# Reordering the opening of a fused attention and feed-forward kernel on eight cores

## The chip, the cores and the metric

The kernel runs on the eight NeuronCores of one Trainium2 chip, the same program on each with its own data. No core talks to another. The time is that of the slowest core, in device microseconds (us). A profiled execution also gives the span of every core, from its first to its last instruction, and the clock that TensorE was granted.

## The reference

For each of 4 sequences of 1024 tokens and 128 channels the kernel computes one transformer layer in float32:

```python
n = layernorm(x)
q, k, v = (einsum('bsd,hed->bhse', n, w) for w in (wq, wk, wv))     # 16 heads of 64
scores = where(causal, -1e9, q @ k.T / 8)
heads = softmax(scores) @ v
x = x + layernorm(concat(heads) @ wo.T)
x = x + layernorm((silu(n2 @ wg.T) * (n2 @ wu.T)) @ wd.T)            # n2 = layernorm(x), 384 hidden
```

## The kernel before, in words

Two cores share a sequence. Each has all 1024 keys (8 tiles of 128) and half of the queries (512 rows, in 4 blocks of 128). To keep float32 accuracy with 16-bit matmuls, each operand is split into a high and a low float16 part, and a product is three matmuls (high by high, low by high, high by low). As a rule ScalarE writes the high part from PSUM and VectorE then writes the low part as the difference.

The opening makes everything that the first two heads need. VectorE takes the statistics of the 8 tiles in two groups of 4 (`stats`, `variance`, which ends in `veps`), GpSimd raises `veps` to the power -0.5 (`make_rstd`), and VectorE normalises each tile (`xn`). TensorE transposes the tiles (`misc("x", 0)` and `("x", 1)`), ScalarE copies them out as `xT_hi`, VectorE as `xT_lo`. Meanwhile GpSimd scales the first weights (`scale_first`), ScalarE casts their high part, and GpSimd subtracts for the low part (`low_first`), for keys (w = 1), queries (0) and values (2). At its very start TensorE runs 22 matmuls on zeros (`WARM_UP`), and between transpositions one filler each (`WARM_BETWEEN`).

After that the work is a list of items, `START` for the opening. TensorE and ScalarE go through it in order, VectorE through its own order `START_DVE`:

- `("kd", h, half)` and `("qd", h, 0)`: keys (two halves of 512) and queries of head 0 and head 1, written straight into the stacked operands `ks`, `qs`. For head 1 ScalarE also leaves a copy (`staged`), from which GpSimd makes the low part (`staged_low`).
- `copy_k`, `copy_q`: VectorE repeats the high rows of a head's keys and queries in the duplicate places that the masked (diagonal) tiles read. `copies_made` counts them.
- `("k", u, half)`, `("q", u, 0)`: keys and queries of a pair of heads, 2u and 2u + 1, which SyncE stacks by DMA.
- `("s", h, c)`: scores of head h for its row maxima, five PSUM banks (c = 0 to 4) in turn in the two halves of `s_ps`. VectorE reduces each one; bank n + 2 waits for the maximum of bank n. Bank 2 of a head (`FIRST_DIAGONAL`) is the first one that needs the duplicate rows.
- `("m", h, 0)`: a transposing product makes one row of the maxima, and ScalarE copies it into the stacked queries. Head h's scores wait for it.
- `("st", h, j)`: the transposed scores of slot j (five slots a head), with two exponentials by ScalarE (`p_f`, `p_hi`) and a subtraction by GpSimd or VectorE (`p_lo`). Slot n waits for the exponentials of slot n - 2.
- `("v", g, i)`: values of four heads. The first one also needs `xv`, which GpSimd makes behind the second weights.
- `("pv", h, i)`: probabilities times values.

After `START`, a loop (`schedule`) interleaves the scores of head h, the maxima eight slots ahead, the pair products and the value products of head h - 1. The tail has output projection, layernorms and feed-forward part. PSUM banks of the opening's items come from `FIRST_BANKS` by their place in the list, and an item waits until the previous user of its bank is read (`same_bank`). GpSimd's order in the opening is written out at the end of its block (L1150 ff.). SyncE issues all loads first, then waits for each pair's results in turn and stacks them.

## Time and profile before

| | |
|---|---|
| median of 3 runs | 165.68 us (165.45 to 168.53) |
| profiled execution | 166.98 us |
| its slowest core's span | 165.2 us (core 6; all cores 162.0 to 165.2) |
| TensorE busy (core 6) | 146.0 us, 88% |
| VectorE, ScalarE, GpSimd busy | 134.3, 126.1, 108.0 us |
| granted clock of TensorE | 0.968 on core 6, 0.992 on core 0 |

A busy share is an average over opening, steady part and tail. Times in a trace count from the start of a core's span. A timeline row gives the start in us, the duration in us, engine, line, operation, output and inputs with shapes, the count, and in brackets how long the engine had idled before it and what ended that. A matmul's duration holds its latency; the next one may start before it ends.

### The profile page before, as it was taken

What the parts mean: (1) busy time and instruction counts of PE and PEld (TensorE: products, weight loads), DVE (VectorE), ACT (ScalarE), POOL (GpSimd) and SP (SyncE); (2) the same over time, 40 slices, a digit from 0 to 9 for tenths busy, and PEclk for the clock granted to TensorE, in tenths of its full rate; (3) what the DMA queues carried; (4) which work ended last, traced back from release to release, by engine and by line L of the source; (5) the groups of instructions that cost most, each with busy time, mean ns of one, the idle gap of its engine ahead of it and who ended that gap; (6) DMA issues with size and microseconds to landing.
All of it is one profiled execution on the core that took longest, in us unless ns stands there. A gap on an engine that the chain in (4) does not pass through costs nothing.

```text
span 165.2 us, 5314 instructions; the slowest of 8 cores (162.0 to 165.2 us)
## 1 busy us (share of the span) xinstructions
PE 146.0 (88%) x2005; PEld 107.6 (65%) x2005; DVE 134.3 (81%) x339; ACT 126.1 (76%) x263; POOL 108.0 (65%) x160
## 2 busy tenths in 40 slices
PE   7869869599999989989996999999999998997930
PEld 2333338268877877879685868877897886763720
DVE  1676899679899798989896989899797755778684
ACT  3225949768999997998897799989998999341720
POOL 0563787886969876995789579967767932024261
PEclk9987999879999999999999999999999999999995
DMA  5899077657763960572084109603920000000001
GB/s 146 176 215 299 29 170 156 165 152 184 165 152 63 223 124 11 131 173 53 4 200 112 43 4 214 139 4 67 236 55 6 0 4 0 4 0 0 4 0 64
DMA packets 12201, 16.30 MB, mean 99 GB/s; under 512 B 1680, under 2 KB 7824, under 8 KB 12176
## 3 DMA queue, kind: packets, MB, share of 16 engines
q1 hardware_dynamic: 11744, 15.77, 40.8%
q8 instruction: 16, 0.26, 0.8%
q10 hardware_dynamic: 432, 0.20, 0.4%
q14 instruction: 9, 0.07, 0.1%
HBM read 5.60 MB, written 0.26 MB: 36 GB/s over the span
## 4 chain that ended last, share of the span: by engine, by line
PE 49%; DVE 15%; ACT 12%; issue 8%; DMA 8%; POOL 3%; SPq 3%; ACTq 0%; DVEq 0%; POOLq 0%
PE st_ps L657 6%; DMA ks_all<-k_lo 5%; PE s_ps L634 5%; PE st_ps L659 4%; ACT p_hi L866 4%; PE o_ps L693 4%; PE o_ps L689 4%; PE o_ps L690 4%; DVE part_max L992 3%; DMA w_raw<-wq 3%; ACT p_f L863 3%; PE misc_ps L536 2%; PE misc_ps L544 2%; PE misc_ps L543 2%; PE misc_ps L542 2%
## 5 line engine op out<-in xcount | busy, mean ns | idle before, releaser
L1176 POOL TENSOR_TENSOR p_lo<-p_f,p_hi 128x448 f16<-128x448 f32 (+1 forms) x67 | 70.9, 1067 | 23.0 <-ACT p_hi L866 22.5
L992 DVE TENSOR_REDUCE part_max<-s_ps 128x1 f32<-128x512 f32 (+1 forms) x80 | 54.1, 684 | 5.2 <-PE s_ps L634 2.8
L863 ACT ACTIVATE p_f<-st_ps 128x448 f32<-128x448 f32 (+1 forms) x80 | 46.1, 577 | 7.7 <-PE st_ps L660 7.0
L866 ACT ACTIVATE p_hi<-st_ps 128x448 f16<-128x448 f32 (+1 forms) x80 | 46.4, 580 | 0.0
L657 PE MATMUL st_ps<-qs_all,ks_all 128*128 128x512 f16 (+7 forms) x128 | 33.2, 287 | 2.2 <-ACT p_hi L866 1.2
L690 PE MATMUL o_ps<-v_ext,p_hi 128*128 128x64 f16 x300 | 32.9, 193 | 0.0
L689 PE MATMUL o_ps<-v_ext,p_hi 128*128 128x65 f16 x300 | 32.9, 193 | 0.0
L693 PE MATMUL o_ps<-v_ext,p_lo 128*128 128x65 f16 x300 | 29.8, 194 | 0.0
L659 PE MATMUL st_ps<-qs_all,ks_all 65*128 65x448 f16 (+6 forms) x112 | 29.4, 276 | 0.0
L689 PEld LDWEIGHTS o_ps<-v_ext,p_hi 128*128 128x128 f16 x300 | 27.8, 98 | 1.6
L690 PEld LDWEIGHTS o_ps<-v_ext,p_hi 128*128 128x128 f16 x300 | 26.1, 97 | 1.8
L634 PE MATMUL s_ps<-ks_all,qs_all 128*128 128x512 f16 (+1 forms) x64 | 20.8, 334 | 3.7 <-issue 2.2
L693 PEld LDWEIGHTS o_ps<-v_ext,p_lo 128*128 128x128 f16 x300 | 24.0, 97 | 0.0
L660 PE MATMUL st_ps<-qs_all,ks_all 128*128 128x64 f16 x128 | 23.6, 194 | 0.0
L660 PEld LDWEIGHTS st_ps<-qs_all,ks_all 128*128 128x128 f16 x128 | 12.6, 99 | 5.4 <-issue 0.2
L1135 POOL TENSOR_TENSOR rstd<-veps,minus_half 128x2 f32<-128x2 f32 (+1 forms) x8 | 6.3, 790 | 14.2 <-DVE veps L934 14.2
L657 PEld LDWEIGHTS st_ps<-qs_all,ks_all 128*128 128x128 f16 x128 | 12.0, 98 | 4.8 <-ACT p_hi L866 2.7
L636 PE MATMUL s_ps<-ks_all,qs_all 128*128 128x128 f16 x128 | 14.9, 220 | 0.0
L1014 DVE TENSOR_TENSOR p_lo<-p_f,p_hi 128x448 f16<-128x448 f32 (+1 forms) x13 | 11.0, 843 | 1.7 <-ACT p_hi L866 1.7
L969 DVE SCALAR_TENSOR_TENSOR v_ext<-misc_ps,v_ext 128x512 f16<-128x512 f32 x14 | 9.6, 686 | 3.1 <-ACT v_ext L851 3.1
L659 PEld LDWEIGHTS st_ps<-qs_all,ks_all 65*128 65x128 f16 x112 | 10.9, 97 | 1.0 <-issue 0.3
L636 PEld LDWEIGHTS s_ps<-ks_all,qs_all 128*128 128x128 f16 x128 | 10.2, 98 | 2.0
(210 smaller groups left out, 338.4 us busy)
## 6 DMA issues: line engine op xcount, KB each, us to landing
ks_all<-k_hi SPq DMA_DIRECT2D x14, 256.0 KB, 3.5
qs_all<-q_hi SPq DMA_DIRECT2D x14, 192.0 KB, 3.7
ks_all<-k_lo SPq DMA_DIRECT2D x14, 128.0 KB, 3.5
qs_all<-aux_q SPq DMA_DIRECT2D x3, 384.0 KB, 6.3
qs_all<-q_hi SPq DMA_DIRECT2D x14, 64.0 KB, 3.8
qs_all<-q_lo SPq DMA_DIRECT2D x14, 64.0 KB, 2.1
ks_all<-aux_k SPq DMA_DIRECT2D x3, 256.0 KB, 7.1
x_sb<-xk SPq DMA_DIRECT2D x2, 256.0 KB, 4.0
```

Source lines behind the costliest of these rows:

```text
L634: last = mm(o[:, 0:full * P], q[:, 0, rows], k[:, 0, t0 * P:(t0 + full) * P], start=True, stop=True)
L636: last = mm(o[:, (t - t0) * P:(t - t0 + 1) * P], q[:, 1 + t % 2, rows], k[:, 1, t * P:(t + 1) * P], start=True, stop=True)
L657: mm(o, k[:, 0, key], q[:, 0, q0:ROWS], start=True, stop=False)
L659: mm(o[:, GROUP:], k[0:HEAD + 1, 1, key], q[0:HEAD + 1, 3, q1:ROWS], start=False, stop=False)
L660: last = mm(o[:, 0:GROUP], k[:, 1, key], q[:, 3, q0:q1], start=False, stop=True)
L689: mm(o, chunk(p_hi, t), value(t)[:, HEAD:2 * HEAD + 1], start=start, stop=False)
L690: mm(o[:, 0:HEAD], chunk(p_hi, t), value(t)[:, 0:HEAD], start=False, stop=False)
L693: return mm(o, chunk(p_lo, t), value(t)[:, HEAD:2 * HEAD + 1], start=False, stop=stop)
L863: nc.scalar.activation(p_f[:, j, 0:SLOT_WIDTH[j]], scored, ACT.Exp)
L866: nc.scalar.activation(slot_part(p_hi, h, j), scored, ACT.Exp).then_inc(exp_done, 1)
L992: nc.vector.tensor_reduce(part_max[:, h % 2, cols], s_ps[:, n % 2, 0:len(parts) * keys].rearrange("p (i k) -> p i k", k=keys), AX_X, ALU.m ...
L1176: gp.tensor_tensor(slot_part(p_lo, h, j), p_f[:, j, 0:SLOT_WIDTH[j]], slot_part(p_hi, h, j), ALU.subtract).then_inc(lo_done["pool"], 1)
```

## The change

Six edits, all in the opening:

1. GpSimd scales only the key weights first, makes their low part, then the first `rstd`. Scaling of the query weights comes behind that, scaling of the value weights behind the normalisations, and the low part of the value weights behind the second key weights. ScalarE's cast for the value weights moves behind head 0's queries.
2. More columns for TensorE's fillers: each has 256 instead of 128 columns, two stand ahead of tile 4's transposition, and two of 512 columns ahead of head 0's keys.
3. VectorE repeats head 0's queries ahead of the first maximum, not behind it.
4. Head 1's duplicate rows are written by two DMAs that SyncE issues; its bank 2 waits for these (`copied_in`).
5. VectorE takes all five maxima of head 1 in a row and the values' low parts behind them.
6. In the list of TensorE and ScalarE the value products 1 to 3 move one place later, and head 1's row of maxima goes ahead of the last of them. By their places that row now uses bank 5 and the last value product bank 0.

```diff
@@ -111,7 +111,8 @@
 FIRST_WEIGHTS = [1, 0, 2]
 
 WARM_UP = 22
-WARM_BETWEEN = {(0, 1): 1, (0, 2): 1, (0, 3): 1, (1, 1): 1, (1, 2): 1, (1, 3): 1}
+WARM_BETWEEN = {(0, 1): 1, (0, 2): 1, (0, 3): 1, (1, 0): 2, (1, 1): 1, (1, 2): 1, (1, 3): 1}
+WARM_KEYS = 2
 KEEP_WARM = (23, 4, 1)
 POOL_H = 4
 K_BUFS = 3
@@ -133,16 +134,16 @@
     + misc_items(("qd", 1, 0)) + [("s", 0, 0), ("s", 0, 1)] + misc_items(("k", 1, 0)) + [("s", 0, 2)]
     + misc_items(("k", 1, 1)) + [("s", 0, 3)] + misc_items(("q", 1, 0)) + [("s", 0, 4)] + misc_items(("m", 0, 0))
     + [("s", 1, 0), ("s", 1, 1), ("st", 0, 0)] + misc_items(("v", 0, 0)) + [("st", 0, 1), ("s", 1, 2)]
-    + misc_items(("v", 0, 1)) + [("st", 0, 2), ("s", 1, 3)] + misc_items(("v", 0, 2)) + [("st", 0, 3), ("s", 1, 4)]
-    + misc_items(("v", 0, 3)) + [("st", 0, 4)] + misc_items(("m", 1, 0))
+    + [("st", 0, 2), ("s", 1, 3)] + misc_items(("v", 0, 1)) + [("st", 0, 3), ("s", 1, 4)]
+    + misc_items(("v", 0, 2)) + [("st", 0, 4)] + misc_items(("m", 1, 0), ("v", 0, 3))
 )
 
 START_DVE = (
     misc_items(("x", 0, 0), ("x", 1, 0), ("kd", 0, 0), ("kd", 0, 1)) + [("copy_k", 0, 0)] + misc_items(("qd", 0, 0))
-    + [("s", 0, 0), ("copy_q", 0, 0), ("s", 0, 1), ("s", 0, 2), ("s", 0, 3), ("s", 0, 4)]
-    + misc_items(("k", 1, 0), ("k", 1, 1), ("q", 1, 0)) + [("s", 1, 0), ("copy_k", 1, 0), ("copy_q", 1, 0), ("s", 1, 1)]
-    + misc_items(("v", 0, 0)) + [("s", 1, 2)] + misc_items(("v", 0, 1)) + [("s", 1, 3)] + misc_items(("v", 0, 2))
-    + [("s", 1, 4)] + misc_items(("v", 0, 3), ("kd", 1, 0), ("kd", 1, 1), ("qd", 1, 0), ("m", 0, 0), ("m", 1, 0))
+    + [("copy_q", 0, 0), ("s", 0, 0), ("s", 0, 1), ("s", 0, 2), ("s", 0, 3), ("s", 0, 4)]
+    + misc_items(("k", 1, 0), ("k", 1, 1), ("q", 1, 0)) + [("s", 1, c) for c in range(NM)]
+    + misc_items(("v", 0, 0), ("v", 0, 1), ("v", 0, 2), ("v", 0, 3))
+    + misc_items(("kd", 1, 0), ("kd", 1, 1), ("qd", 1, 0), ("m", 0, 0), ("m", 1, 0))
     + [("st", 0, j) for j in range(NS)]
 )
 
@@ -336,6 +337,7 @@
         k_stacked = [[sem(f"k_stacked{b}{h}") for h in range(2)] for b in range(K_BUFS)]
         q_lo_stacked = [[sem(f"q_lo_stacked{b}{h}") for h in range(2)] for b in range(K_BUFS)]
         q_stacked = [[sem(f"q_stacked{b}{h}") for h in range(2)] for b in range(K_BUFS)]
+        copied_in = sem("copied_in")
         out_done = sem("out_done")
 
         const_made, ident16_made, ones_made = (
@@ -475,6 +477,12 @@
                 sp.dma_start(w_raw[:, w, 2:, :].rearrange("p u c -> p (u c)"), (wq, wk, wv)[w][:, 2 * P:]
                              ).then_inc(w_in[w], 16)
 
+            sp.wait_ge(misc_hi, misc_at("kd", 1, 1) + 1)
+            sp.dma_start(ks[0][1][0:HEAD, 1, :], ks[0][1][0:HEAD, 0, :]).then_inc(copied_in, 16)
+            sp.wait_ge(misc_hi, misc_at("qd", 1, 0) + 1)
+            sp.dma_start(qs[0][1][0:HEAD, 1:3, :], qs[0][1][0:HEAD, 0, :].unsqueeze(1).to_broadcast([HEAD, 2, ROWS])
+                         ).then_inc(copied_in, 16)
+
             def late_loads(u):
 
                 if u == 1:
@@ -565,7 +573,7 @@
                     for c in range(4):
                         pe.wait_ge(xn_done, u * 4 + c + 1)
                         for _ in range(WARM_BETWEEN.get((u, c), 0)):
-                            mm(s_ps[:, 0, 0:P], zeros[:, 0:P], zeros[:, 0:P], start=True, stop=True)
+                            mm(s_ps[:, 0, 0:2 * P], zeros[:, 0:P], zeros[:, 0:2 * P], start=True, stop=True)
                         last = transposes(bank[:, c * P:(c + 1) * P], [xn[:, u * 4 + c, :]])
                 elif kind == "o":
                     pe.wait_ge(o_done, 2 * u + 2 + half)
@@ -587,6 +595,9 @@
                         for pair in (2 * u, 2 * u + 1) if w == 2 else (u,):
                             if pair > 0 and not twice:
                                 pe.wait_ge(w_lo_done, POOL_ORDER.index((w, pair)) + 1)
+                    if (kind, u, half) == ("kd", 0, 0):
+                        for _ in range(WARM_KEYS):
+                            mm(s_ps[:, 0, :], zeros[:, 0:P], zeros[:, :], start=True, stop=True)
                     if twice and u == 0:
                         pe.wait_ge(misc_lo, lo_count(misc_at("x", 0 if (kind, half) == ("kd", 0) else 1, 0)))
                     w2 = [t[:, w, u, :] for t in ((w_twice_hi, w_twice_lo) if twice else (w_hi, w_lo))]
@@ -626,8 +637,10 @@
                     rows = slice(i * P, (i + 1) * P)
                     full = min(t0 + tiles, 2 * i) - t0
                     o = s_ps[:, n % 2, at:at + tiles * P]
-                    if h < 2 and c == FIRST_DIAGONAL:
-                        pe.wait_ge(copies_made, 2 * (h + 1))
+                    if h == 0 and c == FIRST_DIAGONAL:
+                        pe.wait_ge(copies_made, 2)
+                    if h == 1 and c == FIRST_DIAGONAL:
+                        pe.wait_ge(copied_in, 32)
                     if h < 2 * K_BUFS and c == FIRST_DIAGONAL:
                         pe.wait_ge(spare_in[b], 32)
                     if full > 0:
@@ -819,9 +832,13 @@
             act.wait_ge(const_made, 1)
             nc.scalar.activation(warm[:, :], minus_half[:, :], ACT.Exp)
 
-            for n, w in enumerate(FIRST_WEIGHTS):
-                act.wait_ge(w_scaled, n + 1)
+            def high_first(w):
+
+                act.wait_ge(w_scaled, FIRST_WEIGHTS.index(w) + 1)
                 nc.scalar.copy(first_weights(w_hi, w_twice_hi, w), first_raw(w)).then_inc(w_first_hi, 1)
+
+            high_first(1)
+            high_first(0)
 
             def output_weights(g):
 
@@ -868,6 +885,8 @@
             for item in ITEMS:
                 if item[0] == "misc":
                     misc(*item[1:])
+                    if item[1:] == ("qd", 0, 0):
+                        high_first(2)
                 elif item[0] == "st":
                     if item in OUTPUT_WEIGHTS:
                         output_weights(OUTPUT_WEIGHTS[item])
@@ -1148,15 +1167,14 @@
                                  ALU.subtract).then_inc(w_first_lo, 1)
 
             scale_first(1)
-            scale_first(0)
             low_first(1)
-            scale_first(2)
             pool.wait_ge(const_made, 1)
             make_rstd(0, 4)
-            low_first(0)
+            scale_first(0)
             make_rstd(1, 4)
             pool.wait_ge(xn_done, TILES)
-            low_first(2)
+            low_first(0)
+            scale_first(2)
 
             def weights(w, u):
 
@@ -1188,6 +1206,7 @@
                 weights(w, 1)
 
             second_weights(1)
+            low_first(2)
             second_weights(0)
             pool.wait_ge(const_in, 16)
             gp.tensor_copy(ident16[:, :], ident[:, :]).then_inc(ident16_made, 1)
```

## Rows read from the trace of the kernel before

**Rows 1.** The cores: span and mean granted TensorE clock.

```profile
core 0: 162.8 us, clock 0.992
core 1: 162.0 us, clock 0.983
...
core 6: 165.2 us, clock 0.968
```

**Rows 2.** Windows, core 6: length, busy PE, PEld, DVE, ACT, POOL, clock, DMA.

```profile
12.00:15.00 3.00, 3.00 (x9) 0.95 (x8) 1.39 (x2) 1.29 (x3) 1.87 (x6) 0.57 1.04 236
32.00:35.00 3.00, 3.00 (x11) 1.31 (x10) 1.57 (x3) 1.80 (x4) 2.69 (x7) 0.50 0.94 226
```

**Rows 3.** Timeline of TensorE, core 6.

```profile
1.17 6.46 PE L748 MATMUL s_ps<-zeros 128*128 128x512 f16 x22 [1.17 <-DVE zeros L936]
9.22 0.30 PE L536 MATMUL misc_ps<-ident,xn 128*128 128x128 f32 x1 [1.59 <-DVE xn L948]
...
13.09 0.63 PE L542 MATMUL st_ps<-xT_hi,w_twice_hi 128*128 128x512 f16 x1
...
31.24 0.38 PE L657 MATMUL st_ps<-qs_all,ks_all 128*128 128x512 f16 x1 [0.76 <-ACT qs_all L846]
```

**Rows 4.** Timeline of TensorE, core 1.

```profile
1.17 7.50 PE L748 MATMUL s_ps<-zeros 128*128 128x512 f16 x22 [1.17 <-DVE zeros L936]
9.18 0.30 PE L536 MATMUL misc_ps<-ident,xn 128*128 128x128 f32 x1 [0.51 <-DVE xn L948]
...
12.88 0.39 PE L542 MATMUL st_ps<-xT_hi,w_twice_hi 128*128 128x512 f16 x1 [0.26 <-DVE xT_lo L969]
...
21.26 0.38 PE L579 MATMUL y_ps<-ident,neg_max 128*128 128x128 f16 x4 [1.20 <-issue]
...
29.18 0.38 PE L579 MATMUL misc_ps<-ident,neg_max 128*128 128x128 f16 x4 [0.90 <-DVE neg_max L1005]
30.32 0.38 PE L657 MATMUL st_ps<-qs_all,ks_all 128*128 128x512 f16 x1 [0.76 <-ACT qs_all L846]
```

**Rows 5.** Windows of core 1, steady part.

```profile
80.00:110.00 30.00, 28.58 (x456) 23.23 (x454) 26.62 (x57) 27.26 (x58) 23.96 (x35) 1.00 0.42 99
```

**Rows 6.** Timeline of GpSimd, core 1.

```profile
5.83 0.30 POOL L1141 TENSOR_SCALAR w_raw<-w_raw 128x128 f32<-128x128 f32 x1 [0.78 <-DMA w_raw<-wq]
...
7.29 1.02 POOL L1135 TENSOR_TENSOR rstd<-veps,minus_half 128x4 f32<-128x4 f32 x1
8.28 0.67 POOL L1147 TENSOR_TENSOR w_twice_lo<-w_raw,w_twice_hi 128x256 f16<-128x256 f32 x1
8.91 1.01 POOL L1135 TENSOR_TENSOR rstd<-veps,minus_half 128x4 f32<-128x4 f32 x1
...
21.66 0.43 POOL L1202 TENSOR_TENSOR xv_lo<-xT_lo,key_cols_sb 128x128 f16<-128x128 f16 x1
```

**Rows 7.** Timeline of ScalarE, core 1.

```profile
5.08 0.41 ACT L824 CAST w_twice_hi<-w_raw 128x256 f16<-128x256 f32 x1 [1.45 <-POOL w_raw L1141]
...
24.00 0.61 ACT L851 ACTIVATE v_ext<-misc_ps 128x512 f16<-128x512 f32 x1
...
29.60 0.58 ACT L846 CAST qs_all<-misc_ps 1x512 f16<-1x512 f32 x1
```

**Rows 8.** Timeline of VectorE, core 1.

```profile
7.10 0.25 DVE L934 TENSOR_SCALAR veps<-mv 128x4 f32<-128x4 f32 x1
...
31.17 1.29 DVE L992 TENSOR_REDUCE part_max<-s_ps 128x1 f32<-128x512 f32 x2 [1.01 <-PE s_ps L634]
```

**Rows 9.** Line L948, core 1: min/median/max ns, first and last start.

```profile
L948 DVE TENSOR_SCALAR xn<-x_sb,mv,rstd x8: 335/338/682, 8.3 to 10.7; 128x128 f32<-128x128 f32 x8
```

**Rows 10.** Costliest groups, the page: busy, mean ns, idle before.

```profile
L969 DVE SCALAR_TENSOR_TENSOR v_ext<-misc_ps,v_ext 128x512 f16<-128x512 f32 x14 | 9.6, 686 | 3.1 <-ACT v_ext L851 3.1
```

**Rows 11.** DMA issues, core 6, 0 to 45 us: KB, median us to landing.

```profile
ks_all<-k_hi SPq DMA_DIRECT2D x4, 256.0 KB, 3.5
...
w_raw<-wv SPq DMA_DIRECT2D x1, 384.0 KB, 9.2
```

## The prediction

> **What bounds the kernel now.** I read the cores first. The eight cores do the same work, yet spans run from 162.0 to 165.2 us, and the slowest core has the lowest granted clock [rows 1]. The time is that of the slowest core, so its lost clock is part of what a change to the opening can win. The windows show where it is lost: on core 6 TensorE was granted 0.57 of its clock from 12 to 15 us and 0.50 from 32 to 35, which are stretches at the lower of its two levels, 1.2 instead of 2.4 GHz [rows 2]. Core 1 had neither drop; its 0.983 comes from the tail alone. The same two matmuls stand at 13.09 and 31.24 us on core 6 [rows 3] and at 12.88 and 30.32 on core 1 [rows 4]. Core 1 is therefore the clean clock for the arithmetic, and core 6 shows the price of the drops: 0.92 us by head 1's first scores, 3.2 us by the end [rows 1], so 2.3 us for the second drop and what followed it.
>
> Before each drop TensorE had idled. On core 6 its last warm-up matmul ended at 7.63 us, and it then idled 1.59 us [rows 3]. Ahead of the second drop it idled 0.90 us until head 1's maxima were done and 0.76 us until ScalarE had copied the row of maxima (the same idle times on core 1 [rows 4]).
>
> In the steady part, 80 to 110 us, TensorE is busy 28.58 of 30 us, ScalarE 27.26 and VectorE 26.62 [rows 5]. TensorE bounds it, and the work left is fixed, so what the opening gains is carried to the end unless something right behind the opening takes it back.
>
> **The change, step by step, on core 1.** T is the start of the matmuls of the second half of head 0's keys, 12.88 us now [rows 4].
>
> 1. Deviations. GpSimd now goes scaling, scaling, low part, scaling, then the first `rstd` at 7.29 us, a low part, the second `rstd` at 8.91 [rows 6]. New: ScalarE's high part ends at 5.08 + 0.41 = 5.49 [rows 7], low part 0.67, first `rstd` 1.02, scaling 0.30, second `rstd` 1.01: 7.2 and about 8.45. VectorE's `veps` for tiles 4 to 7 ends at 7.35 [rows 8]; its eight normalisations now start at 8.3, the last at 10.7, with a longest of 682 ns against a median of 338 [rows 9]. They can start at 7.35, and the second four at 8.45, so the last ends near 9.6 instead of 11.07.
>  The long one is the first, while GpSimd's 0.67 us low part runs [rows 6]; three others ran at 0.34 us within the second `rstd`, so I charge nothing for the `rstd` that now lies beside them. The Trainium skill, SBUF — State Buffer, section "Who interferes with whom", has GpSimd and a two-port VectorE instruction lock each other out for a whole instruction; by that alone the second `rstd`, which now starts with the first normalisation, could hold back the other three of tiles 0 to 3, up to 1.0 us. By that, the trace agrees for the low part and not for `rstd` (rival E).
>
> 2. Warm-up matmuls. The 22 at the start end at 8.67 us on core 1 and at 7.63 on core 6 [rows 3, 4]. That end was hidden behind 9.18, the first transposition; now it is the bound on core 1, so the first transposition moves only to 8.6, by 0.6. Six fillers gain 128 columns, and two of 256 are new: at 2.4 GHz 0.32 + 0.21 us. These 1280 columns more beside eight transpositions make TensorE, not VectorE, the pace there: I put the last transposition's end at 10.4. Two fillers of 512 columns ahead of the keys cost 0.43, to 10.83; VectorE's low part of the first four tiles, which the keys need anyway, is done at about 10.8, so they cost nothing there.
>  The second four's high part (0.60) and low part (0.69 [rows 10]) follow 10.4 with two handovers: T becomes 11.8. Gain 1.1 us. On core 6, whose warm-up ends early, T goes from 13.09 to about 11.0.
>
> 3. Copies for head 0 ahead of its first maximum. VectorE waits for that maximum's matmuls anyway, and `copy_q` fits into that wait. TensorE no longer waits with the third bank, and its chain of keys, queries and maxima runs on. The transposing matmuls of maxima `m` of head 0 stand at 21.26, T + 8.4 [rows 4]; new about T + 7.9. ScalarE's cast for the values' weights, half the size of the one of 0.41 [rows 7], about 0.3, now lies behind head 0's queries; head 1's three staged results come 0.3 later, and GpSimd, which must first do the postponed low part and the second query weights, starts on their three subtractions (about 1.2 each) at T + 4.3 and ends at T + 7.9, just as head 1's first maxima want them. It masks the first values at T + 9.8 (now 22.09, T + 9.2 [rows 6]); TensorE's first value matmuls stay at about T + 9.9. Cost of these: nothing, with 0.1 to 0.3 us of cover left.
>
> 4. Head 1's copies by DMA. VectorE loses two short copies. SyncE issues at T + 4.3 = 16.1 and T + 5.6 = 17.4. The wait for head 1's key results stands ahead of nothing else in its queue but the stacking for heads 2 and 3, which is awaited from T + 7 on: two issues of 0.6 are over by then. The transfer is not in the trace: 3.5 us is the nearest row (also within the core's own memory, and larger), 9.2 us the farthest (weights during the opening's load) [rows 11]. I take 3.5: landed at 20.9, asked for by the third bank of head 1 at T + 11 = 22.8.
>
> 5. Maxima ahead of values' low parts. TensorE and ScalarE take the values' second to fourth products one place later, the fourth behind head 1's row of maxima; that one reuses the PSUM bank of the first and so waits for its low part, about T + 15.0, which nothing urgent follows until the row is copied. Head 1's fifth maximum is done at T + 14.4 instead of T + 16.1. Then ScalarE is the bound. It goes without pause from the first values' copy at 24.00 to the row of maxima at 29.60, 5.6 us [rows 7]; one of four value copies (0.48) now stands behind it, and it starts 0.4 earlier against T: the row comes at T + 15.85 instead of T + 16.7, and head 1's first scores at T + 16.5 instead of T + 17.4 [rows 4]. Gain 0.9.
>  But four low parts of the values and one split now follow the maxima on VectorE, the last behind ScalarE's late fourth copy. They end at about T + 18.1. VectorE now idles 1.01 us until head 2's first maximum at 31.17 = T + 18.3 [rows 8]; that idle time pays for them, and the maximum gains only 0.2, later ones 0.4 to 0.6 (TensorE stalls once for the third bank). I take 0.4 of the 0.9.
>
> Sum on a clean core: 1.1 + 0.4 = 1.5 us. Core 1 goes to 160.5. Core 0, clean at 162.8 [rows 1] with later data, goes to 161.2, and is the slowest if no clock drops. For both old drops the idle time shrinks: 1.59 to about 0.5 at most, and 0.90 + 0.76 to pieces of 0.4, 0.3 and 0.8 with work between. So 165.2 becomes 161.2: 4.0 us, and the profiled execution's 166.98 us (1.8 outside the span) 163.0. The median of the runs is 165.68, 1.30 under it. If that is a cost of profiling, the median becomes 161.7; if those runs merely lost less clock, 163.0. **I take 162.5.**
>
> **Rivals.** (A) The forecast, 0.45: 161.4 to 163.4.
> (B) A new clock drop, 0.27. Behind head 0's last maximum TensorE will idle about 1.4 us (T + 6.5 to 7.9), work 0.6, idle 0.5, work 0.4, idle 0.4. That is more than the 0.90 + 0.76 that preceded core 6's second drop. Against it: the same place idles 1.20 now [rows 4], and no core dropped there. Price 0.9 to 2.3 us by [rows 1, 3, 4], the lower end more likely since ScalarE has the bound there: 163.5 (162.7 to 165). The Trainium skill, TensorE: Matmul & The Clock Gate, "What's actually happening", calls the monitor's window free-running, so that the same code drops on one core and not on another; cores 1 and 6 agree.
> (C) VectorE takes the head-1 gain back and, with TensorE bound by the fillers on the cores whose warm-up ends late, T gains only 0.6: 0.13, 164.0 (163.3 to 165). For it: on core 1 the new matmuls are nearly all on the path. Against: it cannot undo the loss of the two drops, of which at least the first is bridged.
> (D) Slower: the copies by DMA land late, 0.06. They are queued behind 384 KB loads which took up to 9.2 us [rows 11]; landing at 26.6 the third bank waits 3.8 us, TensorE drops its clock as after 1.6 us of idle now, another 1.2: 162.5 + 5.0 = 167.5. It costs from 5.4 us of landing time on, and makes the whole slower from about 8.5. Against: the last load lands near 17.7, just as the second copy is issued.
> (E) The second `rstd` does hold the normalisations back by 1.0, 0.04: on core 1 the warm-up hides all but 0.3 of it, on cores like 6 little, but those have 1 us in hand: 162.9.
> (F) The order gains more than I credit (VectorE's backlog costs nothing, all 0.9 carried, profiling offset whole): 0.05, 161.0.
>
> **Chances.** 2% is 3.3 us, that is 162.4; about what this kernel's measurement can tell. Of A about 0.6 lies below (0.27), of B 0.05, and F 0.05: faster 0.37. Slower by over 2% needs D and a bit more, or something unseen: 0.06. Same 0.57. The range 161.2 to 165.0 leaves out D and thin ends.
>
> **What would show it.** First `rstd` near 7.2 and second near 8.45 (step 1); first transposition within 0.1 us of the warm-up's end on late cores (2); T at 11.8, or 11.0 on early ones; head 0's `m` at T + 7.9 (3); both copies landed before T + 10 (4); ScalarE without idle ahead of head 1's row, that row at T + 15.9, VectorE without idle until head 2's first maximum (5); no core under full clock before the tail. Wrong if the clock drops between T + 9 and T + 14 (B), if the third bank of head 1 waits for DMA (D), or if head 2's maxima start later than T + 18.3 (C).

## The result, and the profile after

The changed kernel takes 164.64 us (median of 20 runs) against 166.90 us for the kernel before (20 runs of the same comparison): a ratio of 0.9875, 95% interval 0.985 to 0.990. Some executions, two of the changed kernel's 20 among them, run in a slower state of the chip whatever the kernel, so every ratio here is taken from the fast ones alone. The changed kernel is faster by 1.25%: clear of the measurement's noise, and less than the 2% above which the prediction would have called it faster. Forecast were 162.5 us and a range up to 165.0; the time lies inside the range, 2.1 us above the point. In spans, the sum promised 4.0 us (165.2 to 161.2) and 2.0 arrived.

The three runs shown for the kernel before had a median of 165.68 us; over 20 runs it is 166.90, which is what its profiled execution took (166.98). So these runs show no cost of profiling, and the 1.30 us between profile and median, 0.5 of which I took off, was the scatter of three runs. The profiled execution of the changed kernel took 164.99 us, 1.8 outside its slowest span, as before.

The cores (span and mean granted clock), the answer to [rows 1]; cores 0, 2, 3 and 7 are shown:

```profile
core 0: 162.4 us, clock 0.976
...
core 2: 163.2 us, clock 0.975
core 3: 162.7 us, clock 0.992
...
core 7: 160.2 us, clock 0.985
```

The mean span fell from 163.64 to 162.04 us, the slowest from 165.2 to 163.2. Core 2 has the lowest clock and is the slowest; but core 3 has the highest clock and stands only 0.5 us behind it, while core 7 ends 2.5 us earlier. A lost clock explains little of this spread.

The timeline of GpSimd on core 1, to be held against [rows 6]:

```profile
6.43 1.02 POOL L1154 TENSOR_TENSOR rstd<-veps,minus_half 128x4 f32<-128x4 f32 x1 [0.17 <-DVE veps L953]
7.43 0.30 POOL L1160 TENSOR_SCALAR w_raw<-w_raw 128x128 f32<-128x128 f32 x1
7.84 1.03 POOL L1154 TENSOR_TENSOR rstd<-veps,minus_half 128x4 f32<-128x4 f32 x1
```

The normalisations' line there, as in [rows 9]:

```profile
L967 DVE TENSOR_SCALAR xn<-x_sb,mv,rstd x8: 336/340/348, 7.7 to 9.7; 128x128 f32<-128x128 f32 x8
```

The two `rstd` start 0.9 and 1.1 us earlier, and the eight normalisations run in a row at 0.34 us each: the one of 682 ns is gone. What edit 1 removed was more than two short instructions. In the kernel before, GpSimd could not start `rstd` before it had scaled the value weights, and so it waited for their load. On core 2 `veps` was ready at 5.57 us, and GpSimd's timeline reads:

```profile
7.32 0.30 POOL L1141 TENSOR_SCALAR w_raw<-w_raw 128x128 f32<-128x128 f32 x1 [0.70 <-DMA w_raw<-wv]
7.58 1.02 POOL L1135 TENSOR_TENSOR rstd<-veps,minus_half 128x4 f32<-128x4 f32 x1
```

Over the eight cores the first `rstd` started 0.8 to 2.4 us behind `veps`; in the changed kernel it starts 0.2 us behind it on all eight. But GpSimd on core 1 still waited 0.17 us for VectorE's `veps`, and VectorE's timeline shows why:

```profile
5.83 0.45 DVE L953 TENSOR_SCALAR veps<-mv 128x4 f32<-128x4 f32 x1
6.20 0.86 DVE L943 BATCH_NORM_STATS2 bst<-x_sb 128x6 f32<-128x128 f32 x4
...
7.50 0.25 DVE L953 TENSOR_SCALAR veps<-mv 128x4 f32<-128x4 f32 x1
```

In the kernel before the same `veps` took 0.17 us on core 1. GpSimd's first low part (5.59 to 6.26) now runs beside it and it takes 0.45, on all eight cores 0.42 to 0.45. The second half of the statistics starts 0.3 us later for it.

TensorE of core 1, the answer to [rows 4]:

```profile
1.17 7.79 PE L761 MATMUL s_ps<-zeros 128*128 128x512 f16 x22 [1.17 <-DVE zeros L955]
...
11.14 0.39 PE L550 MATMUL st_ps<-xT_hi,w_twice_hi 128*128 128x512 f16 x1
...
12.13 0.39 PE L550 MATMUL st_ps<-xT_hi,w_twice_hi 128*128 128x512 f16 x1 [0.16 <-DVE xT_lo L988]
...
22.20 0.27 PE L550 MATMUL misc_ps<-w_hi,xv_hi 128*128 128x256 f16 x1 [0.42 <-POOL xv_lo L1221]
...
26.75 0.38 PE L587 MATMUL y_ps<-ident,neg_max 128*128 128x128 f16 x4 [0.20 <-DVE neg_max L1024]
...
28.88 0.38 PE L670 MATMUL st_ps<-qs_all,ks_all 128*128 128x512 f16 x1 [0.79 <-ACT qs_all L863]
```

T, the start of the second half of the keys, is 12.13 instead of 12.88 (0.75 earlier; 1.0 in the mean of the eight cores). Head 1's maxima wait 0.20 us where they waited 0.90, and its first scores stand at T + 16.75 instead of T + 17.44, 0.69 earlier against T. By head 2 that second gain is gone. VectorE's timeline on core 1:

```profile
29.39 0.69 DVE L988 SCALAR_TENSOR_TENSOR v_ext<-misc_ps,v_ext 128x512 f16<-128x512 f32 x1 [0.99 <-ACT v_ext L868]
30.00 0.85 DVE L1033 TENSOR_TENSOR p_lo<-p_f,p_hi 128x448 f16<-128x448 f32 x1
30.78 1.27 DVE L1011 TENSOR_REDUCE part_max<-s_ps 128x1 f32<-128x512 f32 x2
```

ScalarE's copy of head 2's row of maxima, core 1, first in the kernel before:

```profile
37.44 0.58 ACT L846 CAST qs_all<-misc_ps 1x512 f16<-1x512 f32 x1
```

The same copy in the changed kernel:

```profile
36.74 0.58 ACT L863 CAST qs_all<-misc_ps 1x512 f16<-1x512 f32 x1
```

That is T + 24.56 and T + 24.61. VectorE sits 0.99 us idle, waiting for ScalarE's copy of the last values, with the split (the subtraction `p_lo`) and head 2's first maximum behind it; that maximum stands at T + 18.65, before at T + 18.29 [rows 4, 8].

Windows of core 0 show the one kind of clock drop left (length, busy PE, PEld, DVE, ACT, POOL, granted clock, DMA share, GB/s):

```profile
12.00:15.00 3.00, 3.00 (x15) 1.20 (x14) 2.47 (x5) 2.57 (x6) 1.10 (x3) 1.00 1.02 227
21.00:23.00 2.00, 1.58 (x9) 1.02 (x8) 1.27 (x3) 1.09 (x2) 1.85 (x7) 0.62 1.06 261
23.00:26.00 3.00, 3.00 (x26) 2.29 (x25) 1.47 (x3) 2.64 (x6) 2.07 (x3) 0.68 0.80 178
32.00:35.00 3.00, 2.70 (x28) 1.80 (x29) 3.00 (x7) 1.87 (x5) 2.79 (x7) 1.00 0.02 7
```

The drops of [rows 2] are gone from this core's 12 to 15 and 32 to 35 us. A new one stands at 21.5 to 25 us, behind idle times of 1.20, 0.33 and 0.42 us; cores 0 and 2 have it. On core 0 T is 11.47, and head 1's row of maxima 28.74 = T + 17.3, where a core without it has T + 16.0: the drop costs 1.2 us there. In its profiled execution the kernel before had 8 drops on 6 cores, the changed one has 2.

### The profile page after: what moved, and what is told of

Same layout as the page of the kernel before. It is cut to its first block, busy times and chain, and to the rows that moved or that the text cites. A ratio compares the mean times of both kernels' runs of the same rounds, so it can differ in the third digit from the quotient of the medians.

```text
span 163.2 us, 5321 instructions; the slowest of 8 cores (160.2 to 163.2 us)
## 1 busy us (share of the span) xinstructions
PE 145.9 (89%) x2009; PEld 108.2 (66%) x2009; DVE 133.9 (82%) x337; ACT 126.1 (77%) x263; POOL 107.7 (66%) x160
## 3 DMA queue, kind: packets, MB, share of 16 engines
q1 hardware_dynamic: 11968, 16.03, 41.9%
## 4 chain that ended last, share of the span: by engine, by line
PE 51%; ACT 14%; DVE 10%; issue 8%; DMA 7%; POOL 6%; SPq 2%; DVEq 0%; POOLq 0%; ACTq 0%
PE st_ps L670 7%; DMA ks_all<-k_lo 5%; PE st_ps L672 5%; ACT p_hi L883 5%; PE s_ps L647 4%; PE o_ps L706 4%; PE o_ps L702 4%; PE o_ps L703 4%; ACT p_f L880 3%; PE misc_ps L544 3%; PE s_ps L649 2%; PE misc_ps L550 2%; PE misc_ps L552 2%; PE misc_ps L551 2%; DMA x_sb<-xk 2%
## 5 line engine op out<-in xcount | busy, mean ns | idle before, releaser
L988 DVE SCALAR_TENSOR_TENSOR v_ext<-misc_ps,v_ext 128x512 f16<-128x512 f32 x15 | 10.2, 686 | 3.7 <-ACT v_ext L868 3.7
```

## The experiments

"Drops" below are stretches at the lower clock, counted over the eight cores of one profiled execution. "m1" and "m2" are the starts of ScalarE's copy of head 1's and head 2's row of maxima on cores without a drop, against their T. Ratios are to the kernel before on the same chip; T, marks and drops come from one profiled execution of each kernel. T also moves with the arrival of the data: the same kernel has a mean T of 11.59 in f_warm19 and 11.89 in g_again.

| kernel | ratio (95%) | mean T | m1 - T | m2 - T | drops |
|---|---|---|---|---|---|
| before | 1 | 12.94 | 16.71 | 24.55 | 8 |
| changed | 0.9875 (0.985 to 0.990) | 11.93 | 16.02 | 24.60 | 2 |
| u_norm | 0.9941 (0.991 to 0.998) | 13.15 | 15.77 | 24.35 | 1 |
| u_fill | 0.9897 (0.986 to 0.993) | 12.00 | 16.02 | 24.60 | 3 |
| u_max | 0.9906 (0.987 to 0.994) | 11.80 | 16.50 | 24.36 | 6 |
| u_dma | 0.9890 (0.986 to 0.992) | 11.89 | 16.03 | 24.61 | 1 |
| b_norm | 0.9911 (0.986 to 0.996) | 12.05 | 17.56 | 25.40 | 2 |
| b_nodrop | 0.9937 (0.988 to 0.999) | 13.16 | 16.71 | 24.55 | 2 |
| u_order | 0.9888 (0.984 to 0.993) | 12.05 | 17.56 | 25.40 | 0 |
| b_copy | 0.9939 (0.990 to 0.997) | 12.01 | 16.54 | 24.38 | 8 |
| after_again (changed, once more) | 0.9891 (0.984 to 0.994) | 11.98 | 16.02 | 24.60 | 3 |
| m_v03 | 0.9845 (0.979 to 0.990) | 11.94 | 16.02 | 24.17 | 1 |
| m_fill0 | 0.9874 (0.982 to 0.993) | 11.91 | 16.02 | 24.61 | 0 |
| m_stack | 0.9852 (0.980 to 0.991) | 11.77 | 16.02 | 24.60 | 3 |
| m_all4 | 0.9795 (0.975 to 0.984) | 11.74 | 15.74 | 23.88 | 0 |
| f_warm19 | 0.9773 (0.973 to 0.982) | 11.59 | 15.73 | 23.88 | 0 |
| g_again (the same) | 0.9809 (0.971 to 0.991) | 11.89 | 15.73 | 23.88 | 0 |
| g_nodma | 0.9831 (0.975 to 0.991) | 11.90 | 15.74 | 23.89 | 0 |

Left out of the marks, though they had no drop: cores 1 and 4 of f_warm19 and cores 0 and 2 of g_nodma, which are dealt with there.

### One edit undone at a time

**u_norm**: the changed kernel with edit 1 undone.

```diff
             scale_first(1)
+            scale_first(0)
             low_first(1)
+            scale_first(2)
             make_rstd(0, 4)
-            scale_first(0)
+            low_first(0)
             make_rstd(1, 4)
...
```

> The changed kernel with GpSimd's and ScalarE's old order of the first weights and deviations. Theory 1 (the earlier deviations are worth most of the gain at T, the second half of head 0's keys): T goes back from about 12.1 to 12.9 us on a core without a clock drop, every later mark up to head 2's row of maxima moves with it, and the time is 0.7 to 1.0 us above the changed kernel (ratio to before 0.992 to 0.994). Rival (the end of the warm-up matmuls and the data's arrival set T, not the deviations): T stays within 0.2 us and the time within 0.3 us (0.986 to 0.989).

T goes back to 13.15 and over half of the gain with it. It is the only single undo whose interval stands clear of the changed kernel's. Edit 1 is the main cause of the gain. GpSimd's wait for the value weights is back too: 1.27 us on core 2, where `rstd` starts at 8.25, 2.1 us behind `veps`.

**u_fill**: the fillers of before (edit 2 undone).

```diff
-WARM_BETWEEN = {(0, 1): 1, (0, 2): 1, (0, 3): 1, (1, 0): 2, (1, 1): 1, (1, 2): 1, (1, 3): 1}
-WARM_KEYS = 2
+WARM_BETWEEN = {(0, 1): 1, (0, 2): 1, (0, 3): 1, (1, 1): 1, (1, 2): 1, (1, 3): 1}
+WARM_KEYS = 0
```

> The changed kernel with the old warm-up fillers (128 columns, none ahead of tile 4 or the keys). Theory 1 (fillers now cost time, as the idle stretch that they bridge is already gone with the earlier deviations): T 0.1 to 0.4 us earlier, no clock drop at 11 to 15 us on any core, time 0.2 us below the changed kernel (ratio 0.984 to 0.988). Rival (the fillers hold the clock): one or more cores drop to half clock between 10 and 15 us, 0.9 us on that core, ratio 0.990 to 0.994.

T does not get earlier without the fillers (12.00 against 11.93), so they do not hold it up. Two early drops, at about T, are back. The time is not told apart from the changed kernel's.

**u_max**: the orders of before for head 1's maxima and the values (edits 5 and 6 undone).

```diff
-    + misc_items(("k", 1, 0), ("k", 1, 1), ("q", 1, 0)) + [("s", 1, c) for c in range(NM)]
-    + misc_items(("v", 0, 0), ("v", 0, 1), ("v", 0, 2), ("v", 0, 3))
+    + misc_items(("k", 1, 0), ("k", 1, 1), ("q", 1, 0)) + [("s", 1, 0), ("s", 1, 1)]
+    + misc_items(("v", 0, 0)) + [("s", 1, 2)] + misc_items(("v", 0, 1)) + [("s", 1, 3)] + misc_items(("v", 0, 2))
...
```

> The changed kernel with the old order of head 1's maxima, of the values' low parts and of the value products; head 1's duplicate rows still by DMA, head 0's copy still early. Theory 1 (VectorE's backlog takes the whole gain of the new order back by head 2's first maxima): head 1's first scores 0.7 us later than in the changed kernel, head 2's row of maxima at the same time within 0.2, time within 0.3 us (ratio 0.986 to 0.990). Rival (it carries the 0.4 us that I forecast, and shortens the idle stretch ahead of head 1's scores, which makes the clock drop): cores with a drop at 28 to 35 us come back, time 0.5 to 1.5 us higher (0.991 to 0.997).

Head 1's row comes 0.48 later, yet head 2's comes 0.24 earlier: on a core that keeps its clock, edits 5 and 6 lose time by head 2. But four drops around 30 us are back. None of the twelve profiles with the new order has a drop there; of those with the old order, the four without fillers ahead of head 1's `m` (before, u_max, b_norm, b_copy) all do. So what the new order gives is a shorter wait ahead of head 1's scores, and with it the clock. In time this kernel is not told apart from the changed one.

**u_dma**: head 1's copies back on VectorE, behind its first maximum (edit 4 undone).

```diff
-            sp.wait_ge(misc_hi, misc_at("kd", 1, 1) + 1)
-            sp.dma_start(ks[0][1][0:HEAD, 1, :], ks[0][1][0:HEAD, 0, :]).then_inc(copied_in, 16)
...
-                        pe.wait_ge(copied_in, 32)
+                        pe.wait_ge(copies_made, 4)
```

> The changed kernel with head 1's duplicate rows written by VectorE again, behind head 1's first maximum. VectorE gets 0.7 us more to do ahead of head 1's row of maxima. Theory 1 (ScalarE bounds that row, with VectorE only 0.2 to 0.5 us in hand, and its backlog behind the row reaches head 2): row 0.2 us later, head 2's first maximum 0.2 to 0.7 later, time 0.2 to 0.7 us up (0.989 to 0.992). Rival (the DMA copies cost as much as they save, through SyncE and the queue ahead of the stacking of heads 2 and 3): time equal or lower (0.985 to 0.988).

Every mark is within 0.04 us of the changed kernel's. In the changed kernel the DMAs landed 3.6 and 3.3 us after their issue at 16.18 and 17.42, and bank 2 of head 1 started at 23.24 without waiting for them. The edit shows no gain and no cost; my expectation of a later row missed.

### Taking the lost 0.4 us back, and the drops

**m_v03**: VectorE takes the low part of the last values behind head 2's first two maxima.

```diff
-ITEMS_DVE = START_DVE + ITEMS[len(START):-len(END)] + END_DVE
+ITEMS_DVE = START_DVE + AFTER_START[:3] + misc_items(("v", 0, 3)) + AFTER_START[3:] + END_DVE
```

> The changed kernel with the last of the values' low parts on VectorE moved behind head 2's first two maxima, so that VectorE no longer waits for ScalarE's fourth value copy and head 2's first maximum does not queue behind it. Theory 1 (VectorE's backlog takes back what the new order of the maxima won): head 2's first maximum 0.7 to 1.0 us earlier, TensorE's 0.57 and 0.20 us waits ahead of head 2's third and fourth bank gone, head 2's row of maxima at T + 23.8 to 24.1 instead of T + 24.6, time 0.4 us lower (0.984 to 0.987). Rival (TensorE or ScalarE, not VectorE, sets head 2's row): row within 0.15 us of T + 24.6 and time unchanged.

m2 moves from T + 24.60 to T + 24.17, and the ratio is 0.9845. So the last low part, with the wait of 0.99 us ahead of it, is what ate the gain at the marks; the time alone does not tell this kernel from the changed one. VectorE's timeline on its core 5, where T is 12.67, with a GpSimd row for later:

```profile
28.73 1.03 POOL L1196 TENSOR_TENSOR p_lo<-p_f,p_hi 128x448 f16<-128x448 f32 x1 [0.32 <-ACT p_hi L885]
...
28.85 1.40 DVE L1035 TENSOR_TENSOR p_lo<-p_f,p_hi 128x448 f16<-128x448 f32 x1
30.26 1.29 DVE L1013 TENSOR_REDUCE part_max<-s_ps 128x1 f32<-128x512 f32 x2
31.46 0.68 DVE L990 SCALAR_TENSOR_TENSOR v_ext<-misc_ps,v_ext 128x512 f16<-128x512 f32 x1
```

The maximum starts at T + 17.59, 1.06 us earlier against T than in the changed kernel.

**m_fill0**: four matmuls of 512 columns on zeros ahead of head 0's maxima `m`, where TensorE idles 1.20 us.

```diff
+                    if u == 0:
+                        for _ in range(4):
+                            mm(bank[:, :], zeros[:, 0:P], zeros[:, :], start=True, stop=True)
```

> The changed kernel with four more matmuls on zeros (512 columns, 0.86 us at full clock) in the 1.2 us in which TensorE waits for head 0's maxima. Theory 1 (this idle stretch is what drops the clock 17.1 us after it rose on some cores): no core with that drop, no mark of an undisturbed core moved by more than 0.1 us, and as such a core lost 1.2 us by head 1's row, the time 0.2 to 0.4 us lower (0.984 to 0.987). Rival (the drop belongs to another stretch, the later waits for maxima and masked values): the drop is still there on some core and the time unchanged.

No drop is left and the marks do not move, and the ratio, 0.9874, is the changed kernel's. Its interval, 0.982 to 0.993, reaches 1 us to either side, near what such a drop costs its own core, so this bounds the worth of the last two drops loosely.

**m_stack**: SyncE stacks the low keys of the even head before it waits for the queries.

```diff
-                sp.wait_ge(misc_hi, misc_at("q", u, 0) + 1)
-                queries_high(0)
...
                 keys_low(0)
+                sp.wait_ge(misc_hi, misc_at("q", u, 0) + 1)
+                queries_high(0)
```

> The changed kernel with SyncE stacking the first head's low key parts ahead of its wait for the queries, 1.2 to 1.9 us earlier. Theory 1 (what the opening gains is partly lost where the first maxima of heads 4, 6, 8 ... wait for that stacking; these waits also spread the undisturbed cores by 2 us behind the same opening): the waits named for the low key parts fall from 0.5 to 1.5 us a core to under 0.3, time 0.4 to 0.9 us lower (0.982 to 0.987). Rival (the queries' transfers land last as well, so that the wait only changes its name, or the transfers slow each other): waits and time within 0.2 us.

TensorE's waits ahead of maxima scores from 38 to 118 us are 1.75 us per core instead of 2.38, and the stretch from m2 to the end 124.41 instead of 125.19 us. But the changed kernel itself, once more in after_again, has 1.98 and 124.86, and m_all4, which holds this edit, 2.09 and 124.73. And the wait changed its name: almost all of it is now put down to the high rows of the queries (`qs_all<-q_hi`), which land last. That is the rival that I had written down, so a worth of this edit is not shown. TensorE's waits in the steady part of the changed kernel, first on core 7:

```profile
69.79 0.38 PE L647 MATMUL s_ps<-ks_all,qs_all 128*128 128x512 f16 x1 [0.45 <-DMA ks_all<-k_lo]
85.41 0.38 PE L647 MATMUL s_ps<-ks_all,qs_all 128*128 128x512 f16 x1 [0.80 <-DVE part_max L1011]
```

Then on core 4:

```profile
70.46 0.38 PE L647 MATMUL s_ps<-ks_all,qs_all 128*128 128x512 f16 x1 [0.56 <-DMA ks_all<-k_lo]
86.10 0.38 PE L647 MATMUL s_ps<-ks_all,qs_all 128*128 128x512 f16 x1 [0.83 <-DVE part_max L1011]
102.11 0.38 PE L647 MATMUL s_ps<-ks_all,qs_all 128*128 128x512 f16 x1 [1.19 <-DVE part_max L1011]
```

Neither had a drop. Core 7 waits 1.25 us here and spans 160.2 us, core 4 waits 2.58 us and spans 162.4. Three of the five rows name VectorE, but wrongly: on core 7 its maximum had ended at 84.82, and the even head's low keys, issued at 80.98, landed at 85.31, just ahead of the scores at 85.41; on core 4 they landed at 102.02, ahead of 102.11. So the stacked low keys arrive by DMA just when they are asked for, and a core whose transfers take longer pays again in each pair. The ratio (0.9852) does not tell this kernel from the changed one.

**m_all4**: the three together, and the masking of the first values (`xv_hi`, `xv_lo`) ahead of the postponed `low_first(2)` on GpSimd.

```diff
             second_weights(1)
+            gp.tensor_tensor(xv_hi[:, :], xT_hi[:, 0, :], key_cols_sb[:, :], ALU.mult).then_inc(xv_made, 1)
+            gp.tensor_tensor(xv_lo[:, :], xT_lo[:, 0, :], key_cols_sb[:, :], ALU.mult).then_inc(xv_made, 1)
             low_first(2)
```

> The three edits together, and GpSimd's masking of the first values moved into its idle stretch ahead of the value weights' low part, so that TensorE's 0.42 us wait for it goes. Theory 1 (the parts are independent): the sum, 1.0 to 1.8 us below the changed kernel, ratio 0.977 to 0.982, head 1's row of maxima at T + 15.7. Rival (they overlap, each gain uncovering the next wait, ScalarE's chain first): 0.3 to 0.8 us, 0.983 to 0.986.

0.9795: m1 and m2 are 0.28 and 0.72 earlier against T than in the changed kernel, and there is no drop. Head 1's 0.28 comes with the masking and the rest, 0.44, is what m_v03 gave. The masking has a price in waiting: GpSimd's queue now stands until the key mask (`key_in`) has landed, up to 1.1 us on core 4.

### Each half of the change alone, on the kernel before

**b_nodrop**: only fillers: those of edit 2, four of 512 columns ahead of head 0's `m` and three ahead of head 1's.

```diff
+FILL = {0: 4, 1: 3}
...
+                    for _ in range(FILL.get(u, 0)):
+                        mm(bank[:, :], zeros[:, 0:P], zeros[:, :], start=True, stop=True)
```

> The kernel before, with fillers only: the changed kernel's fillers between transpositions and ahead of the keys, four of 512 columns ahead of head 0's row of maxima, three ahead of head 1's; nothing else moved. It measures what the clock drops cost. My forecast put 2.5 of its 4.0 us on the two drops of the slowest core: then ratio 0.984 to 0.987. The present theory (a drop costs 0.9 to 1.2 us on its core, but the cores are spread by 1.5 to 2.5 us anyway, by their data's arrival and by waits for stacked keys, so that the slowest one gains about a third of that): no drop on any core, mean span 0.8 to 1.1 us lower, ratio 0.992 to 0.996.

8 drops become 2 and the time falls by 0.6%, about 1 us (0.1 to 2.0 by the interval). The term that I had put at 2.5 us was this one. Both drops left are early ones. Window of core 0:

```profile
12.00:15.00 3.00, 3.00 (x10) 1.38 (x9) 0.93 (x2) 0.79 (x2) 2.34 (x8) 0.53 1.04 220
```

T is 14.56 there: fillers at half the clock stand in the way of the keys.

**b_norm**: only edit 1.

```diff
             scale_first(1)
-            scale_first(0)
             low_first(1)
-            scale_first(2)
             make_rstd(0, 4)
+            scale_first(0)
...
```

> The kernel before with the changed order of GpSimd and ScalarE alone (edit 1). Theory 1 (this edit is worth about half of the whole gain): T near 12.0 us instead of 12.9, head 2's row of maxima at T + 24.6 on an undisturbed core, clock drops still on some cores, ratio 0.992 to 0.995. Rival (the old fillers and VectorE's old order hide it, or the drops become more frequent): 0.997 to 1.001.

T is 0.9 earlier, as in the changed kernel, but m1 and m2 stand 0.85 later against it. The timeline of core 1 (GpSimd, VectorE, TensorE) shows where:

```profile
16.43 1.15 POOL L1189 TENSOR_TENSOR ks_all<-out_sb,ks_all 64x512 f16<-64x512 f32 x1
...
16.50 1.35 DVE L981 COPY qs_all<-qs_all 64x1024 f16<-64x1024 f16 x1
...
17.96 0.27 PE L634 MATMUL s_ps<-ks_all,qs_all 128*128 128x256 f16 x1 [1.24 <-issue]
```

The copy of head 0's queries took 0.51 us in the kernel before. Here it starts 0.07 us behind GpSimd's subtraction and ends 0.27 us after it, and TensorE's third bank waits for it.

**u_order**: b_norm with the fillers of b_nodrop.

```diff
+WARM_KEYS = 2
+FILL = {0: 4, 1: 3}
```

> The kernel before with the changed GpSimd and ScalarE order and the fillers of b_nodrop, but VectorE's and TensorE's old lists, and all copies on VectorE in their old places. Theory 1 (the new lists and the DMA copies are worth nothing by head 2's row of maxima): T near 12.0, row at T + 24.6, ratio 0.985 to 0.989, the same as the changed kernel. Rival (they carry the 0.4 us of my forecast): ratio 0.989 to 0.992.

0.9888 without any drop, though m1 and m2 stand 0.85 us later against T than in the kernel before: new lists and DMA copies are not needed for a gain of this size. Its stretch from m2 to the end is shorter (124.4 us, as in b_norm, against 125.2 and 124.9 in the changed kernel's two profiles), and so are its waits in the steady part (1.51 us per core, b_norm 1.56, against 2.38 and 1.98). That is where it makes up for its marks; why, I can't explain.

**b_copy** and the changed kernel again (**after_again**) on one chip: b_norm with `copy_q` ahead of head 0's first maximum.

```diff
-    + [("s", 0, 0), ("copy_q", 0, 0), ("s", 0, 1), ("s", 0, 2), ("s", 0, 3), ("s", 0, 4)]
+    + [("copy_q", 0, 0), ("s", 0, 0), ("s", 0, 1), ("s", 0, 2), ("s", 0, 3), ("s", 0, 4)]
```

> b_norm with one more edit: VectorE copies head 0's queries ahead of its first maximum instead of behind it. Theory 1 (behind the maximum the copy meets GpSimd's first staged subtraction and is held until that ends, 0.85 us): the copy takes 0.5 us again, TensorE's wait of 1.24 us ahead of head 0's third bank goes to under 0.3, head 0's row of maxima stands at T + 8.3 to 8.8 instead of T + 9.6, head 2's at T + 24.5 instead of T + 25.4; ratio 0.985 to 0.990. Rival (GpSimd's staged subtractions, now later, set the rows themselves): rows stay at T + 9.6 and T + 25.4.

> The changed kernel once more, on the chip of b_copy. If the new lists and the DMA copies are worth nothing once the copy is early, it lies within 0.3% of b_copy; by the forecast's 0.4 us it is 0.2 to 0.3% faster still. Ratio to before 0.985 to 0.990.

The copy is back at 0.54 us and m2 at T + 24.38, 0.17 us under the kernel before. Yet the ratio is 0.9939, worse than expected and no better than b_norm's 0.9911, beside 0.9891 (0.984 to 0.994) for the changed kernel: 8 drops are back. What the fillers and the new lists add to edits 1 and 3 is mainly that TensorE keeps its clock; the two intervals overlap, so this rests on the drop counts as much as on the times.

**f_warm19**: m_all4 with 19 warm-up matmuls instead of 22.

```diff
-WARM_UP = 22
+WARM_UP = 19
```

> m_all4 with 19 instead of 22 warm-up matmuls, which end 0.64 us earlier at full clock. Theory 1 (on about half of the cores the end of the warm-up sets the first transposition, and there T is 0.2 to 0.4 us later than the data allow): T 11.5 instead of 11.8 in the mean, no drop, ratio 0.977 to 0.979. Rival (the shorter warm-up leaves an idle stretch again that drops the clock on some cores near 12 us, 0.9 us each): ratio 0.980 to 0.983.

162.78 us, 0.9773 of the kernel before and better than the changed kernel; beside m_all4 (0.9795) it is not told apart. Nor can T be credited to the shorter warm-up: the same kernel again has 11.89, m_all4 11.74. Core 1 has the earliest T, 11.04, and is the slowest core. TensorE's timeline there:

```profile
1.17 6.68 PE L766 MATMUL s_ps<-zeros 128*128 128x512 f16 x19 [1.17 <-DVE zeros L960]
...
11.04 0.39 PE L552 MATMUL st_ps<-xT_hi,w_twice_hi 128*128 128x512 f16 x1 [0.18 <-DVE xT_lo L993]
...
23.96 0.27 PE L652 MATMUL s_ps<-ks_all,qs_all 128*128 128x256 f16 x1 [1.32 <-issue]
```

The wait of 1.32 us is ahead of head 1's third bank. The copy of the queries that it needs, in the DMA issues of that core (KB, us to landing):

```profile
qs_all<-qs_all SPq DMA_DIRECT2D x1, 128.0 KB, 7.5
```

Issued at 16.33, it landed at 23.8; on the other cores it took 2.4 to 4.1 us. Head 1's row came at T + 17.47 instead of T + 15.73. The late copy is rival D's mechanism, on one core, but not all of this delay. On cores 1 and 4 GpSimd had waited 2.0 us for the key mask ahead of the masking that m_all4 moved forward, and its low part of head 1's queries came late. The timeline of core 4 (GpSimd, TensorE), where no copy was late:

```profile
13.49 0.64 POOL L1216 TENSOR_TENSOR xv_hi<-xT_hi,key_cols_sb 128x128 f16<-128x128 f16 x1 [2.00 <-DMA key_ones_sb<-key_ones]
...
20.27 0.59 PE L652 MATMUL s_ps<-ks_all,qs_all 128*128 128x512 f16 x2 [0.79 <-POOL qs_all L1207]
```

There the row came at T + 16.37, 0.6 us late. Two more runs asked whether the late copy comes again.

**g_again**: f_warm19 unchanged. **g_nodma**: f_warm19 with the copies back on VectorE (the edit of u_dma).

> The best kernel so far, unchanged, beside it on the same chip. Theory 1: a core with T at or under 11.2 again waits over 0.5 us ahead of head 1's third bank. Theory 2: no core does. Either way 0.975 to 0.981.

> The best kernel so far (three orders mended, 19 warm-up matmuls) with edit 4 undone: VectorE makes head 1's duplicate rows behind head 1's first maximum. In the best kernel's profile core 1, with T at 11.04, waited 1.32 us ahead of head 1's third bank: its queries' copy, issued at 16.33, landed only 7.5 us later (2.4 to 4.1 on the other cores), and that core, 160.8 us, was the slowest. Theory 1: the copy by DMA is late on a core whose T is early, as forecast in rival D; without it no core waits there, head 1's row of maxima is at T + 15.7 to 15.9 on all eight cores, and the time is 0.2 to 0.5 us lower (ratio 0.975 to 0.977). Theory 2: it was chance on one core and the slowest core is set by later waits: ratio 0.977 to 0.980. Rival: VectorE's two copies run beside GpSimd's subtractions and cost 0.5 us or more: head 1's row at T + 16.3, ratio 0.981.

In g_again no core waits for that bank; the landing took 2.4 to 3.3 us on all eight, with T from 11.26 to 12.47, so no core was as early as core 1 had been. Two others were: core 1 of after_again (T at 11.05) and core 0 of u_fill (11.16), and their copies landed after 4.2 and 2.6 us. In g_nodma seven cores wait 0.53 us ahead of the same bank for VectorE, and on six of these m1 is the same to 0.02; on cores 0 and 2, where GpSimd had waited 1.6 and 1.3 us for the key mask, it is 0.24 and 0.05 later. The ratios are not told apart. Landings of 5.4 to 5.6 us on three cores of other profiles held nothing up, so the late landing is a risk of the copies by DMA whose wait was seen once, and no steady cost.

## Why the prediction missed its number, step by step

Two terms of the sum failed: what the clock drops cost (2.3 us for core 6's second drop and what followed it; it is 1.2), and the 0.4 us that step 5 was to carry past head 2 (nothing arrived).

**Step 1, order right, end 0.4 late.** By the sum the two `rstd` would end at 7.2 and 8.45 and the last normalisation at 9.6; they end at 7.45, 8.87 and 10.0. The data of core 1 came 0.13 us later; the rest is the 0.28 us that `veps` lost beside GpSimd's low part. I had named that low part as what stretched the old normalisation to 682 ns, moved it, and did not ask what VectorE would do beside it in its new place. Rival E is false: normalisations beside the second `rstd` ran at 0.34 us.

**Step 2, mechanism right, T mis-sized.** The first transposition follows the warm-up directly, and the gain is bounded by that, as forecast. But the warm-up itself took 7.79 instead of 7.50 us, since the clock rose 0.6 us later, so T on core 1 is 12.13, not 11.8: gain 0.75 instead of 1.1. For cores whose warm-up ends early "about 11.0" was forecast. Core 0 has 11.47, with its last normalisation ending at 9.6, just as forecast, so 11.0 was too low by its own terms. Cores 5 and 6 have 12.20 and 12.10, and TensorE idles 0.9 us there ahead of the first transposition, not "0.5 at most". On such cores the chain of data, statistics and normalisations, not TensorE, has the bound, and it is what `veps` delays. u_fill shows that the fillers did not set T, as rival C had it.

**Step 3, times right, one cost missed.** Head 0's row and the first values stand where they were put: maxima `m` at T + 7.91 (7.9 forecast), the first value product at T + 10.07 (9.9). But I costed `copy_q` as one that merely "fits into that wait". b_norm shows that without edit 3, edit 1 would have given 0.85 us back. By the marks edit 3 is no makeweight: it takes the copy out of GpSimd's way. In time no run shows its worth, as b_copy lost its clock again.

**Step 4, right.** Landing after 3.6 and 3.3 us, forecast 3.5. Rival D did not decide; its mechanism was seen on one core of f_warm19, with a wait of 1.32 us.

**Step 5, first half right, second half wrong.** Head 1's row came at T + 16.02 (15.85 forecast), its scores at T + 16.75 (16.5). Of this gain I carried 0.4 us to the end, by a maximum of head 2 at T + 18.1; it came at T + 18.65, and nothing was left at m2. That was the sign that I had named for rival C, whose point on VectorE was the true one. I had seen that the last low part stands behind ScalarE's late copy, but had its backlog end at T + 18.1, paid for by the old idle time of 1.01 us. ScalarE's copy starts at T + 16.62 instead of T + 15.16, so VectorE spent that idle time (0.99 us) ahead of the low part instead, and the low part's own time came on top. The split, too, took 0.85 us instead of 0.61.

**Slowest core and drops, the largest miss.** I read the whole distance from a clean core to core 6's 165.2 as the price of its drops. The kernel before already showed otherwise. ScalarE's copy of head 2's row of maxima on its core 6:

```profile
39.53 0.58 ACT L846 CAST qs_all<-misc_ps 1x512 f16<-1x512 f32 x1
```

Core 1 has it at 37.44. Of these 2.1 us 0.2 is T and 1.9 the two drops, 1.2 of it the second one, as on cores 3, 4 and 5, which had only that. The other 1.1 us arose from there to the end, where both cores had the full clock up to the tail. b_nodrop measured the drops for the whole chip: 1 us, with two drops left and T 0.2 later, and 2.5 lies outside its interval.

I also expected 161.2 from the best case, core 0 with all the gains. The slowest core without a drop in the changed kernel is core 3, 162.7. Of these 1.5 us 0.6 is T (12.59 against 12.0, its data came late), 0.4 is step 5, and 0.4 the stretch from m2 to the end. Core 2, with one drop, stands 0.5 above it. So there is a scatter between cores that never lose their clock: T differs through data arrival, and waits for stacked keys come and go, as on cores 4 and 7. A straight line through m2 and span of the 48 cores of six kernels (before, changed, the four undone) has a slope of 0.99, so a us at m2 is a us at the end, but single cores lie 0.6 us (standard deviation) and up to 1.4 us off it. The slowest of eight draws from the top of that scatter in every kernel.

**Rival B** occurred: a new drop behind the idle time at head 0's maxima, on two cores, each 1.2 us at head 1's row. The rival's range, 162.7 to 165, holds the measured time, but m_fill0 speaks against it as what made the time: without it the ratio is the same, to about 1 us either way.

**The scale of runs.** Taking 0.5 us off for a difference between one profile and a median of three was wrong. By the 20 runs there is none.

What stays open: whether the new lists and the copies by DMA are worth anything in time beyond fewer drops (u_order 0.9888, changed 0.9875 and 0.9891, not resolved), why the steady part is shorter in b_norm and u_order, and what spreads it from core to core beyond the waits for stacked keys.

## What to carry to other kernels

The slowest of eight cores is not a clean core plus its clock losses: before a lost clock is priced by the distance between two cores, take a clean core at the top of the spread as the floor, and look at what its waits are. Follow a gain to the next shared mark (here head 2's row of maxima), not to the first one that moves; an item that is moved behind a late producer blocks the whole engine queue behind it, and moving that one item on (m_v03) gave the gain back. Edit 1 is the same lesson the other way round, as GpSimd's `rstd` had stood behind a load that it did not need, and the masking of m_all4 put a load ahead of its queue again. When a stage shifts in time, look at what GpSimd runs beside each VectorE instruction in the new position, the small ones too.
